# Moving the state space weight products, the skip additions and the x1 stage of a two-layer model

**Profiler page.** How to read it: one execution, slowest core, us unless ns; L and a number is a source line. 1 busy time by engine, 2 the same in 40 slices (tenths; PEclk the granted TensorE clock), 3 DMA queues, 4 the chain that set the end, 5 groups by cost and what they waited for, 6 DMA issues and landing times.

```text
span 601.5 us, 10365 instructions
## 1 busy us (share of the span) xinstructions
PE 487.8 (81%) x2968; PEld 374.7 (62%) x2968; DVE 332.1 (55%) x1123; ACT 286.4 (48%) x906; POOL 187.0 (31%) x192
## 2 busy tenths in 40 slices
PE   5669983389799898754998397999899999999940
PEld 4434531256646666653657164668899999999940
DVE  1751475936543697899268937101355555555516
ACT  4452676454246486651203853341355556665520
POOL 6500000600000000000300001777567777777750
PEclk9979997599779898876897887998699999999975
DMA  6550000000000000068000010222111222111128
GB/s 203 153 172 0 2 0 0 1 0 1 1 1 1 0 2 0 2 279 349 1 1 2 1 79 6 61 59 60 45 47 53 58 57 54 55 55 55 54 72 318
DMA packets 11713, 35.44 MB, mean 59 GB/s; under 512 B 4721, under 2 KB 5451, under 8 KB 11147
## 3 DMA queue, kind: packets, MB, share of 16 engines
q1 hardware_dynamic: 5451, 20.23, 9.1%
q0 software_dynamic: 6208, 14.55, 8.6%
HBM read 27.36 MB, written 7.41 MB: 58 GB/s over the span
## 4 chain that ended last, share of the span: by engine, by line
PE 63%; DVE 21%; ACT 9%; issue 2%; DMA 2%; SPq 1%; POOL 1%; DVEq 0%; POOLq 0%
PE pst L1238 48%; PE pst L1590 5%; DVE sb_x_row L780 3%; PE pst L1419 2%; DVE sb_bn L766 2%; ACT sb_sq L645 2%; PE pst L1473 2%; ACT sb_lpad L713 2%; DVE sb_early L1005 2%; DMA sb_late<-ys 1%; PE pst L1607 1%; ACT sb_work L635 1%; DVE sb_h L1026 1%; DVE sb_x_row L939 1%; DVE sb_late L1026 1%
## 5 line engine op out<-in xcount | busy, mean ns | idle before, releaser
L743 ACT ACTIVATE sb_sq<-pst,sb_b1T 128x128 f32<-128x128 f32 x316 | 90.5, 369 | 71.8 <-PE pst L1238 71.8
L1238 PE MATMUL pst<-sb_xT,sb_zc 128*128 128x128 f32 x632 | 86.2, 280 | 2.0 <-DVE sb_xT L1209 1.9
L1238 PE MATMUL pst<-sb_work,sb_sq 128*128 x632 | 84.5, 277 | 0.5 <-DVE sb_x_row L1213 0.5
L477 POOL DMA_INDIRECT sb_area<-rows,sb_row_list x56 | 54.5, 973 | 96.9 <-DVE sb_row_list L1175 80.2
L1238 PEld LDWEIGHTS pst<-sb_xT,sb_zc 128*128 128x128 f32 x632 | 78.7, 196 | 3.2 <-issue 2.3
L1238 PE MATMUL pst<-sb_xT,sb_w_e 128*128 128x512 f32 x128 | 69.3, 673 | 13.1 <-ACT sb_late L703 10.6
L1238 PEld LDWEIGHTS pst<-sb_work,sb_sq 128*128 128x128 f32 x632 | 77.7, 194 | 0.7 <-issue 0.7
L486 POOL DMA_INDIRECT ys<-sb_area,sb_dest_list x56 | 55.2, 985 | 23.4 <-issue 12.8
L465 POOL TENSOR_TENSOR sb_h<-sb_h,sb_row 128x512 f32<-128x512 f32 x4 | 4.9, 1267 | 170.7 <-DVE sb_x_row L780 170.7
L1207 DVE COPY sb_zc<-sb_early 128x512 f32 x79 | 36.1, 457 | 36.1 <-issue 29.3
L1238 PEld LDWEIGHTS pst<-sb_xT,sb_w_e 128*128 128x128 f32 x128 | 24.6, 214 | 42.7 <-ACT sb_late L703 21.4
(11 more groups left out here) (279 smaller groups left out, 845.9 us busy)
## 6 DMA issues: line engine op xcount, KB each, us to landing
sb_work<-in_ffn_w SPq DMA_DIRECT2D x1, 4096.0 KB, 13.5
sb_early<-in_ffn_w SPq DMA_DIRECT2D x1, 4096.0 KB, 12.4
sb_late<-ys SPq DMA_DIRECT2D x4, 512.0 KB, 6.7
sb_row<-in_rows SPq DMA_DIRECT2D x1, 1216.0 KB, 7.1
rows<-sb_x_row SPq DMA_DIRECT2D x1, 1152.0 KB, 4.2
sb_w_e<-in_moe_w SPq DMA_DIRECT2D x2, 512.0 KB
sb_w_e<-in_ffn_w SPq DMA_DIRECT2D x2, 512.0 KB, 3.9
sb_xT<-ys SPq DMA_DIRECT2D x2, 512.0 KB, 7.9
```

The costliest lines, as they stand in the source:

```text
L477: pool.indirect_dma_start(out=xin(n), out_offset=None, in_=rows_dram[0:T, :], in_offset=bass.IndirectOffsetOnAxis(ap=row_list[:, n:n + 1], ...
L743: ins = nc.scalar.activation(hT[:, n % 2, f, :], bank[4 + n % 2][:, f * P:(f + 1) * P], ACT.Gelu, bias=b1T[:, bass.ds(e * FC + f, 1)])
L1238: return nc.tensor.matmul(out_, lhsT, rhs, start=start, stop=stop)
```

**Timings so far.**

| what | value |
|---|---|
| time before, median of 3 runs | 601.68 us (600.45 to 602.93) |
| time of the profiled execution | 603.55 us |
| its span | 601.5 us |
| mean granted TensorE clock | 0.883 of full |
| TensorE busy | 487.8 us (81%) |
| VectorE busy | 332.1 us (55%) |
| ScalarE busy | 286.4 us (48%) |
| GpSimd busy | 187.0 us (31%) |
| chain that ended last | TensorE 63%, VectorE 21%, ScalarE 9% |

**Task.**

```python
# block 1: xn = rms(layernorm(h)); skip = layernorm(h)
l1 = xn @ W1 + b1;  l2 = xn @ W2 + b2
l1 = pointwise(depthwise_conv9(l1))          # folded into nine 128x128 taps
r, i = sigmoid(l1 @ Wr + br), sigmoid(l1 @ Wi + bi)
log_a = -8 * softplus(lam) * r
l1 = linear_scan(a=exp(log_a), b=sqrt(1 - exp(2*log_a)) * (i * l1))
x1 = l1 * gelu(l2) + skip
xn2 = rms(x1)
u = xn2 @ Wm1 + bm1
h = h + (gelu(u) * u) @ Wm2 + bm2 + x1
...
# block 3: a state space scan over time, state of 64
s = s @ A.T + x_t @ Bm.T
y_t = (s @ Cm.T + x_t @ Dm.T) @ Wo.T + bo
```

**Modification.** The products of weights are all formed ahead of the first transposes. The `q` are no longer one 128-column matmul each: 1, 1, 2, 4, 4 and 4 of them are formed at a time, from those before times a power of A. TensorE's and ScalarE's streams in the convolution hold none of them any more. VectorE signals when a group of `skip` (the normalised rows) is there, and GpSimd then adds it and the bias into `h`; VectorE later adds the transposed product to both `skip` and `h`. The steps from the product to the first MLP matmul are put in turn by group, and the transposes of groups 2 and 3 are put inside the MLP loop. One weight load (`w_bT`) moves ahead among the loads.

```diff
-        def ssm_keys(lo, hi):
-            keys = []
-            for i in range(lo, hi):
-                keys += [("q", i)] + ([("pow", i)] if i < POW_LEVELS else [])
-            return keys
-
+        ssm_keys = [("pow", 0), ("q", 0), ("pow", 1), ("q", 1), ("pow", 2), ("q", 2), ("pow", 3), ("q", 4), ("pow", 4),
+                    ("q", 8), ("pow", 5), ("q", 12), ("pow", 6), ("w_b",), ("pow", 7), ("pow", 8), ("pow", 9),
+                    ("fir",), ("ext",), ("ext2",)]
+        q_width = {0: 1, 1: 1, 2: 2, 4: 4, 8: 4, 12: 4}
...
-            for dst, src in ((w_c, ssm_c), (w_oT, ssm_woT), (w_a, ssm_a), (w_d, ssm_d)):
+            for dst, src in ((w_c, ssm_c), (w_oT, ssm_woT), (w_a, ssm_a), (w_d, ssm_d), (w_bT, ssm_bT)):
...
-                pool.wait_ge(x1_ready, g + 1)
+                pool.wait_ge(skip_ready, g + 1)
...
             copy_out(tm, ("woC",), woC[:], NS, P)
-            ssm_copies(0, 3)
+            ssm_copies(0, 6)
             act.wait_ge(ld_const, 32)
             act.wait_ge(lam_dve, 1)
             nc.scalar.activation(lamv[:, 1:2], lamv[:, 0:1], ACT.Exp).then_inc(lam_act, 1)
             act.wait_ge(lam_dve, 2)
             nc.scalar.activation(lamv[:, 3:4], lamv[:, 2:3], ACT.Ln).then_inc(lam_act, 1)
-            ssm_copies(3, 9)
+            ssm_copies(6, 14)
             root(V_A, 0)
+            ssm_copies(14, len(ssm_keys))
...
+            squares_x1(0)
+            squares_x1(1)
+            squares_x1(2)
+            take_xT("xT_b", 0, scale=column("g"))
+            squares_x1(3)
+            take_xT("xT_b", 1, scale=column("g"))
             for g in G:
                 for m in range(MULT):
-                    n = g * MULT + m
-                    src = mq.full(act, ("wm1", g, m))
-                    if n >= 2:
-                        act.wait_ge(mq.emptied, mq.at[("wm1", g, m)] - 1)
-                    nc.scalar.activation(zc[:, n % 2, :], src, ACT.Gelu,
-                                         bias=column(f"bm1_{m}")).then_inc(gelu_ready, 1)
+                    gelu_mlp(g, m)
+                    if m == 1 and g + 2 < NG:
+                        take_xT("xT_b", g + 2, scale=column("g"))
...
-            normalise(h, skip, V_A, 0, scale=rstd, signal=False)
-            normalise(h, skip, V_A, 1, scale=rstd, signal=False)
+            normalise(h, skip, V_A, 0, scale=rstd, signal=skip_ready)
+            normalise(h, skip, V_A, 1, scale=rstd, signal=skip_ready)
...
+            def product(g):
                 s = slice(g * GT, (g + 1) * GT)
                 nc.vector.tensor_tensor(prod[:, g * GC:(g + 1) * GC].rearrange("f (i p) -> f i p", i=GT),
                                         lx[:].rearrange("f (p i) -> f i p", i=NT)[:, s, :],
                                         gl[:, g * GC:(g + 1) * GC].rearrange("f (i p) -> f i p", i=GT),
                                         ALU.mult).then_inc(prod_ready, 1)
-            for g in G:
+
+            def add_x1(g):
                 s = slice(g * GT, (g + 1) * GT)
+                dve.wait_ge(base_ready, g + 1)
                 src = tm.full(dve, ("pT", g)).rearrange("p (i f) -> p i f", i=GT)
-                nc.vector.tensor_tensor(skip[:, s, :], src, skip[:, s, :], ALU.add).then_inc(tm.emptied, 1)
-                tm.taken(dve, ("pT", g))
-                link(nc.vector.tensor_copy(qs[:, s], rstd[:, s]))
-                dve.sem_inc(x1_ready, 1)
-            for g in G:
+                nc.vector.tensor_tensor(skip[:, s, :], src, skip[:, s, :], ALU.add).then_inc(x1_ready, 1)
+                nc.vector.tensor_tensor(h[:, s, :], src, h[:, s, :], ALU.add).then_inc(tm.emptied, 1)
...
+            product(0)
+            product(1)
+            add_x1(0)
+            product(2)
+            add_x1(1)
+            norm_x1(0)
+            product(3)
+            add_x1(2)
+            norm_x1(1)
+            add_x1(3)
+            norm_x1(2)
+            norm_x1(3)
+            tm.taken(dve, ("pT", NG - 1))
...
-                dve.wait_ge(base_ready, g + 1)
...
+            def ssm_products():
+
+                tm.taken(pe, ("woC",))
+                for at, key in enumerate(ssm_keys):
+                    name, i = key if len(key) == 2 else (key[0], 0)
+                    if name == "pow":
                         if i:
                             tm.taken(pe, ("pow", i - 1))
                         N, NT_ = (A, AT) if i == 0 else (powers[:, i, 0:NS], powers[:, i, NS:2 * NS])
-                        dst = tm.fill(pe, ("pow", i))
+                        dst = tm.fill(pe, key)
                         mm(dst[0:NS, 0:NS], NT_, N)
-                        mm(dst[0:NS, NS:2 * NS], N, NT_).then_inc(tm.filled, 1)
-
-            def extra_products(n):
-
-                if n == 0:
-                    pe.wait_ge(ld_inner, 32)
-                    dst = tm.fill(pe, ("w_b",))
-                    ins = nc.tensor.transpose(dst[0:NS, 0:P], w_bT[:], ident[:])
-                elif n == 1:
-                    tm.taken(pe, ("w_b",))
-                    dst = tm.fill(pe, ("fir",))
-                    mm(dst[:, 0:P], w_d[:], w_oT[:], True, False)
-                    mm(dst[:, 0:P], w_b, woC[:], False, True)
-                    for j in range(1, GT):
-                        ins = mm(dst[:, j * P:(j + 1) * P], w_b, qT[:, j - 1, :])
-                elif n == 2:
-                    dst = tm.fill(pe, ("ext",))
-                    for at, (a, b) in enumerate(products[0:6]):
-                        mm(dst[0:NS, at * NS:(at + 1) * NS], power(a), powerT(b))
-                    mm(dst[:, 6 * NS:7 * NS], w_b, AT)
-                    ins = mm(dst[:, 7 * NS:8 * NS], w_b, powers[:, 1, NS:2 * NS])
-                else:
-                    tm.taken(pe, ("ext",))
-                    dst = tm.fill(pe, ("ext2",))
-                    mm(dst[0:NS, 0:NS], power(1024), powerT(768))
-                    ins = mm(dst[:, NS:2 * NS], w_b, powerT(3))
-                ins.then_inc(tm.filled, 1)
+                        ins = mm(dst[0:NS, NS:2 * NS], N, NT_)
+                    elif name == "q":
+                        n = q_width[i]
+                        if i:
+                            tm.taken(pe, {1: ("q", 0), 2: ("q", 1), 4: ("q", 2), 8: ("q", 4), 12: ("q", 4)}[i])
+                        src = woC[:] if i == 0 else area_q[0:NS, (i - n if i < 8 else i - 8) * P:(i if i < 8 else i - 4) * P]
+                        dst = tm.fill(pe, key)
+                        ins = mm(dst[0:NS, 0:n * P], power(min(max(i, 1), 8)), src)
+                    elif name == "w_b":
+                        pe.wait_ge(ld_const, 32)
+                        dst = tm.fill(pe, key)
+                        ins = nc.tensor.transpose(dst[0:NS, 0:P], w_bT[:], ident[:])
+                    elif name == "fir":
+                        tm.taken(pe, ("w_b",))
+                        dst = tm.fill(pe, key)
+                        mm(dst[:, 0:P], w_d[:], w_oT[:], True, False)
+                        mm(dst[:, 0:P], w_b, woC[:], False, True)
+                        ins = mm(dst[:, P:GC], w_b, area_q[0:NS, 0:GC - P])
+                    elif name == "ext":
+                        tm.taken(pe, ("pow", POW_LEVELS - 1))
+                        dst = tm.fill(pe, key)
+                        for n, (a, b) in enumerate(products[0:6]):
+                            mm(dst[0:NS, n * NS:(n + 1) * NS], power(a), powerT(b))
+                        mm(dst[:, 6 * NS:7 * NS], w_b, AT)
+                        ins = mm(dst[:, 7 * NS:8 * NS], w_b, powers[:, 1, NS:2 * NS])
+                    else:
+                        tm.taken(pe, ("ext",))
+                        dst = tm.fill(pe, key)
+                        mm(dst[0:NS, 0:NS], power(1024), powerT(768))
+                        ins = mm(dst[:, NS:2 * NS], w_b, powerT(3))
+                    ins.then_inc(tm.filled, 1)
...
-            def ssm_between(c, k):
-
-                n = c * K + k
-                if n == 3:
-                    ssm_products(9, 10)
-                elif 4 <= n <= 9:
-                    if n == 4:
-                        extra_products(0)
-                    ssm_products(n + 6, n + 7)
-                elif n == 10:
-                    extra_products(1)
-                elif n in (2 * K, 2 * K + 1):
-                    extra_products(2 + n - 2 * K)
-
             def branch(g):
                 mm(ma.fill(pe, ("l2", g)), w_attn[:, 1, :], xT[:, g * GC:(g + 1) * GC]).then_inc(ma.filled, 1)
 
-            ssm_products(0, 9)
+            ssm_products()
...
-                    ssm_between(c, k)
...
-                transpose_group("xT_b", g, X_B)
+            transpose_group("xT_b", 0, X_B)
+            transpose_group("xT_b", 1, X_B)
...
+                    if j == 1 and g + 2 < NG:
+                        transpose_group("xT_b", g + 2, X_B)
```

(87 more changed lines are left out.)

**Forecast.** The prediction took the kernel's front to be bound by one chain through three engines, not a full TensorE. Terms +3.4 - 6.3 - 6.1 + 1 = -8.0 us gave 593.7 us, range 589.5 to 598.5 us.

**After the run.** About level: a run takes 0.46% less time than it did.

The changed kernel took 598.69 us (median of 17 executions, 595.78 to 601.61) against 601.65 us before (17 executions, 600.45 to 603.06). The ratio is 0.9954, with a 95% interval of 0.9936 to 0.9971. That is about 3 us faster, 0.5%, where 8 us were forecast, and it lies just above the top of the forecast range.

A forecast was written before the change was run, and what follows sets the result against it.

The forecast's parts named there:

- The x1 stage: First product to first gelu of the MLP: 21.5 us before, about 15.4 by groups and without GpSimd beside VectorE, so -6.1 us.
- the term for the gathers: Gathers: about 5 us of products added before the first transposes delay group 1's root; +3.4 us, carried to the convolution.
- The forecast's own way to a slower kernel: Groups 1 to 3 wait for ScalarE's copies (+9 us), x1 gains only 2 us: about 603 us; slower by over 0.5%: 0.04.
- -6.3 us up to VectorE's take of the second chunk: Convolution: seven q, one power, w_b and fir leave the taps before the second chunk's take, about -6.3 us.
- what ext frees later is hidden by VectorE: Convolution after the second chunk's take: VectorE and the last chunk set the time, so ext's removal gains nothing more.
- +1 us in it: Inside the MLP: the two transposes placed there give back about +1 us.

**Why the prediction was wrong.**

**The measured outcome has one gain and one loss.** The kernel became 3.0 us faster (598.69 against 601.65 us). The x1 stage, from the product with gelu(l2) to the MLP, gave 6.8 us in the traces; the move of the weight products ahead of the first transposes, into the stretch in which the embedding rows are gathered, took back 3 to 5 us of it. With the x1 part alone (GpSimd's additions moved into the convolution, and the turn by group) the kernel took 595.60 us against 602.19 us; with the move of the products alone 606.86 us against 602.19 us. The forecast had -8.0 us.

**The step that failed is the term for the gathers.** The forecast said that the products added ahead of the first transposes are about 5 us, that the square root of group 0 hardly moves, and that the convolution is delayed by 3.4 us, so that the reciprocal of group 1, which follows its root, moves from 24.24 us to 27.6 us. It moved to 32.73 us, and the stage of the convolution began 8.5 us later (46.79 against 38.31). Two waits make this up. The reciprocal of group 0 came 2.7 us later (21.82 against 19.08), and the statistics of group 1 with it. Then the root of group 1 waited another 5.8 us for its turn on ScalarE. With only the last three products (fir, ext, ext2) put back between the taps, the stage began at 40.08 us and the kernel took 592.13 us. Those three are the main cause of the loss: of the 8.5 us they are 5.7 us, the tenth power level and the wide q products 1.8 us, and a later first product 1.0 us. The forecast's own way to a slower kernel had +9 us here, with groups 1 to 3 each waiting for ScalarE's copies; only group 1 waited so, as the reciprocals of groups 2 and 3 follow at the distance of before (5.15 and 5.28 us).

**Why they were priced too low.** In the gathers TensorE runs at half its speed. The profile of before had it: the same four matmuls of two powers in its timeline, in the gathers and in the convolution.

```profile
13.20 0.64 PE L1238 MATMUL pst<-sb_area_pow 64*64 64x64 f32 x4
...
47.84 0.39 PE L1238 MATMUL pst<-sb_area_pow 64*64 64x64 f32 x4
```

The half speed agrees with the Trainium skill, "TensorE: Matmul & The Clock Gate", Part 1, by which the half rate is the default and activity lifts it; five matmuls of zeros ahead of the first product brought a power's four matmuls from 0.65 to 0.41 us, but by 8.95 us they took 0.66 us again. A q product of 512 columns took 1.93 us in the gathers, where a pair of matmuls of 512 columns takes 1.02 to 1.13 us in the convolution. Between the taps of the kernel before, fir, ext and ext2 took 1.4, 1.4 and 0.6 us of TensorE. The forecast does not say from which rows its 5 us came; they fit these durations. In the gathers, from the first matmul of fir, at 23.64 us, to the last of ext2, at 30.74 us, are 7.1 us, in which nothing of the tokens could pass: the transposes of group 0 stand behind them on TensorE, and the root of group 1 stands behind the copy of those transposes on ScalarE, at 32.41 us, although its statistics were ready at 26.60 us.

The first product stood at 6.09 us instead of 5.10 us. One more load ahead of it can explain that only in part, as with the same loads it stood at 5.10 to 5.36 us in three other profiles. With the products moved alone it stood at 5.36 us and the stage of the convolution at 46.05 us, the same 40.7 us behind it.

The faster clock of the run with zeros saved 1.3 us over the first three powers (4.03 instead of 5.31 us from the first product to the first of 512 columns). What it would save in the last three products was not settled, since it didn't last.

**The convolution gave back what was forecast, and then lost some.** The forecast was -6.3 us up to VectorE's take of the second chunk. From the start of the stage to it were 30.6, 29.0 and 29.2 us in three profiles with the products between the taps, and 23.3, 23.3 and 23.7 us in three without: -5.3 to -7.3 us. The forecast then said that what ext frees later is hidden by VectorE. It was hidden, but not free of cost: TensorE stood idle 4.2 us instead of 1.8 us ahead of the gates of the third chunk, its clock fell (0.74 granted from 85 to 90 us, where it was 1.00), and the stretch from the take of the third chunk to that of the fourth took 9.75 us instead of 8.05 us. Three unused matmuls, added where ext had stood, brought the idle time to 1.6 us and the stretch back to 8.05 us. This term, +1.7 us, was missing. So the first product with gelu(l2), forecast at 99.6 us, began at 105.45 us.

**The x1 stage was right in its causes and 1.7 us too small.** Forecast were -6.1 us up to the first gelu of the MLP and +1 us in it, -5.1 us together. Measured from VectorE's take of the fourth chunk, the first gelu came 7.2 us sooner (24.5 instead of 31.7 us) and the MLP took 0.4 us more: -6.8 us. The larger cause is GpSimd beside VectorE, as a view of the norm's source line shows. Before, the sixteen norms, shortest, median and longest in ns:

```profile
L939 DVE TENSOR_SCALAR sb_x_row<-sb_skip,sb_qs x16: 273/281/1301, 112.8 to 120.5; 128x128 f32<-128x128 f32 x16
```

After:

```profile
L936 DVE TENSOR_SCALAR sb_x_row<-sb_skip,sb_qs x16: 278/281/287, 111.5 to 119.0; 128x128 f32<-128x128 f32 x16
```

The median is the same; the longest was 1301 ns, about as long as one of GpSimd's additions (1.26 to 1.32 us), and is 287 ns without them. The four norms that took 3.65 us ended at 116.49 us, 0.08 us behind an addition of GpSimd that ended at 116.41 us. By the Trainium skill, "SBUF — State Buffer", section "SBUF: two separate sides", GpSimd shares one pair of ports with those VectorE instructions that run in a two-port mode or read two inputs from SBUF, and whichever starts first locks it for the whole instruction, "not a bandwidth split"; the trace agrees, in that a norm waited for an addition to end instead of running on at a share of its speed. That the norm is an instruction of this kind no run shows by itself. With GpSimd's additions moved alone, the kernel took 595.78 us against 601.32 us, and the first gelu of the MLP was 4.6 us nearer to the take of the fourth chunk. The turn by group added 2.2 us to that in the traces and nothing that the times resolve, though it is the larger part of the edit.

**The sum.** By the two profiles: +8.5 before the convolution, -7.3 in it, +1.7 at its end, -7.2 up to the first gelu, +0.4 in the MLP, together -3.9 us at the last addition of the MLP, against a forecast of -8.0. The move of the products is +2.9 us of it. That is the low end: the profile of before reached the fourth chunk 1.7 to 2.0 us later than two other profiles with the same TensorE program up to there (92.31 against 90.59 and 90.33 us). Against those two the changed kernel's 95.20 us is 4.6 to 4.9 us late, which agrees with the 4.7 us that the move alone cost in the medians. The rest between the profiled spans (-2.0 us) comes where both kernels are the same and belongs to the spread.

**What to carry to other kernels.**

Work that fills "idle" time ahead of a chain must be priced at the speed the engine has there, and by what stands behind it in each in-order stream: three small products of weights cost some 6 us since the first transposes and a square root stood behind them. Look at two occurrences of one instruction in the trace before taking its duration from either. When GpSimd and VectorE work at once on large tiles and VectorE sets the time, moving GpSimd's work to where VectorE is idle can pay even if VectorE then gets more to do.

**What the runs showed of the hardware.**

- The granted clock reads 1.00 in the gathers of seven of the eight profiles, though matmuls take there 1.6 to 1.9 times as long as later. Only in the profile of the kernel with five matmuls of zeros ahead of the first product, where the clock first rose, does it read 0.50. A 1.00 from the very start of a profile is no evidence of full speed.
- TensorE was busy without a gap from 23.02 to 28.95 us, with products of 64 and 128 rows, and the stages behind it still ran at half speed; one pair of 512 columns at 32.57 us took 2.08 us. By 37.61 us it took 1.13 us.
- Taking work off TensorE where VectorE sets the time lengthened the next stretch by 1.7 us, through its clock.
- Beside an addition of GpSimd of 1.27 us, VectorE's 128x4 copies took 0.35 to 0.65 us instead of 0.17 us and a 128x128 norm up to 1.30 us instead of 0.28 us, but a 128x512 addition of a PSUM bank to one tile of SBUF took 0.69 us, as without GpSimd (0.68 to 0.69 us in the changed kernel).
- The same 440 us of program differed by 5 us between profiled executions. Of the 17 executions of the changed kernel, the two with the highest mean granted clock (0.897) had spans of 593.6 and 594.1 us, the two with the lowest (0.880) 599.1 and 599.4 us.
